# Attention scores of two heads interleaved on TensorE, with the value matmuls split in two parts around them

**Profiler page.** How to read it: one execution, slowest core, us unless ns; L and a number is a source line. 1 busy time by engine, 2 the same in 40 slices (tenths; PEclk the granted TensorE clock), 3 DMA queues, 4 the chain that set the end, 5 groups by cost and what they waited for, 6 DMA issues and landing times.

```text
span 1707.4 us, 30821 instructions
## 1 busy us (share of the span) xinstructions
PE 1391.3 (81%) x8722; PEld 1121.4 (66%) x8723; DVE 1072.3 (63%) x2939; ACT 687.3 (40%) x1742; POOL 479.6 (28%) x353
## 2 busy tenths in 40 slices
PE   1737999995479889898988989899946369999996
PEld 1626888884256667676666767667736358777775
DVE  5784444443277867777787778777856864444442
ACT  1202333333165556564555646555612113333331
POOL 5603777774000000000000000000016216666664
PEclk9999999998688989999999999999985559999998
DMA  6661444444253416070331507033025503343343
GB/s 207 194 201 38 75 75 74 73 74 104 97 99 99 75 38 136 0 152 20 100 72 49 123 2 170 0 99 49 1 68 178 152 24 63 63 66 65 63 68 44
DMA packets 103711, 143.17 MB, mean 84 GB/s; under 512 B 17520, under 2 KB 69360, under 8 KB 103664
## 3 DMA queue, kind: packets, MB, share of 16 engines
q1 hardware_dynamic: 71408, 87.46, 20.2%
q0 software_dynamic: 27648, 38.36, 14.0%
q10 hardware_dynamic: 4608, 16.78, 3.3%
HBM read 76.62 MB, written 65.94 MB: 83 GB/s over the span
## 4 chain that ended last, share of the span: by engine, by line
PE 61%; DVE 16%; issue 8%; ACT 7%; DMA 5%; POOL 1%; DVEq 1%; SPq 1%; POOLq 0%; ACTq 0%; PEldq 0%
PE psum L68 14%; PE psum L70 11%; PE psum L69 11%; PE psum L1253 7%; PE psum L1241 6%; PE psum L630 3%; ACT p_turned L1067 3%; PE psum L1190 3%; ACT p_rows L1057 2%; DVE xf L421 2%; PE psum L624 2%; PE psum L550 2%; DVE negmax L1142 1%; PE psum L544 1%; PE psum L1194 1%
## 5 line engine op out<-in xcount | busy, mean ns | idle before, releaser
L1057 ACT ACTIVATE p_rows<-psum,negmax 128x512 f32<-128x512 f32 (+3 forms) x512 | 261.7, 537 | 80.5 <-DVE negmax L1142 80.5
L1142 DVE TENSOR_REDUCE negmax<-psum 128x1 f32<-128x512 f32 (+3 forms) x512 | 209.9, 483 | 69.3 <-PE psum L1194 68.8
L654 ACT ACTIVATE h<-psum 128x512 f32<-128x512 f32 x144 | 86.1, 598 | 352.9 <-PE psum L70 352.9
L680 DVE TENSOR_TENSOR xt_lo<-psum,xt_hi 128x256 fp32r<-128x256 f32 x144 | 61.2, 425 | 221.7 <-ACT xt_hi L658 221.7
L958 POOL TENSOR_TENSOR a_rstd<-a_var,minus_half 128x4 f32<-128x4 f32 x8 | 8.1, 1013 | 663.3 <-DVE a_var L1119 663.3
L366 POOL DMA_INDIRECT xg<-moe_xf,ids x144 | 142.0, 986 | 164.1 <-DVE ids L530 107.9
L68 PE MATMUL psum<-w_hi,ht_lo 128*128 x576 | 173.9, 302 | 0.8 <-DVE ht_lo L684 0.4
L1241 PE MATMUL psum<-ident,p_rows 128*128 128x128 f32 x1280 | 165.7, 278 | 10.9 <-ACT p_rows L1057 7.8
L1155 DVE TENSOR_SCALAR p_rows<-p_rows,factor 128x128 f32<-128x128 f32 (+3 forms) x512 | 163.2, 383 | 4.5
L1241 PEld LDWEIGHTS psum<-ident,p_rows 128*128 128x128 f32 x1280 | 149.4, 144 | 23.3 <-ACT p_rows L1057 11.3
L69 PE MATMUL psum<-w_lo,ht_hi 128*128 x576 | 161.0, 280 | 0.0
(11 more groups left out here) (158 smaller groups left out, 3069.7 us busy)
## 6 DMA issues: line engine op xcount, KB each, us to landing
staged<-in_w ACTq DMA_DIRECT2D x32, 512.0 KB, 3.7
q_rows<-q_rows_d SPq DMA_DIRECT2D x64, 192.0 KB, 8.1
k_rows<-k_rows_d SPq DMA_DIRECT2D x64, 192.0 KB, 8.6
moe_xf<-xf SPq DMA_DIRECT2D x16, 512.0 KB, 3.9
q_rows_d<-xn_or_qk SPq DMA_DIRECT2D x24, 256.0 KB
k_rows_d<-xn_or_qk SPq DMA_DIRECT2D x24, 256.0 KB
x_rows<-in_x SPq DMA_DIRECT2D x4, 1024.0 KB, 14.2
x_after_first<-x_rows SPq DMA_DIRECT2D x4, 1024.0 KB, 8.8
```

What stands on the lines that cost most here:

```text
L1057: last = act.activation(m.rows_of(h)[:, IN_ROWS[i]:IN_ROWS[i] + (i + 1) * P], s[:, AT_QUERY[i]:AT_QUERY[i] + (i + 1) * P], ACT.Exp, bias=m ...
L1142: dve.tensor_reduce(m.negmax[:, i, h % GH:h % GH + 1], s[:, AT_QUERY[i]:AT_QUERY[i] + (i + 1) * P], AX.X, ALU.max, negate=True).then_inc(s ...
```

**Starting point.**

| | before |
|---|---|
| median of 3 runs | 1703.6 us |
| profiled execution, its own time | 1709.15 us |
| its span in the profile | 1707.4 us |
| attention stage shown here (560 to 1290 us): TensorE busy | 632.49 of 730.00 us |
| the same: VectorE busy | 551.98 us |
| the same: ScalarE busy | 391.27 us |
| the same: granted TensorE clock | 0.96 |

**Computes.**

```python
# B, T, C = 8, 512, 256; HEADS, D_K, D_V = 16, 16, 64
x = x + 0.5 * ffn(layernorm(x))          # 8 experts, top 2
def attn(x, Wq, Wk, Wv, Wo):             # x: layernorm(x)
    q, k, v = heads(x @ Wq), heads(x @ Wk), heads(x @ Wv)
    scores = einsum('bhqd,bhkd->bhqk', q, k) / sqrt(D_K)
    scores = where(causal, -inf, scores)
    ctx = einsum('bhqk,bhkd->bhqd', softmax(scores), v)
    return ctx.transpose(0, 2, 1, 3).reshape(B, T, HEADS * D_V) @ Wo
x = x + attn(layernorm(x))
x = x + 0.5 * ffn(layernorm(x))
```

**Modification.** In steps_of_batch, the score steps of heads h and h + 1 become one step that holds both PSUM sets and waits for both to be free. Its matmuls alternate between the two heads for each block of query rows, and the causal masks of both heads follow after all score matmuls, those of head h first. The value matmuls of a pair come in two parts: part 0 (key blocks 0 and 1, that is 512 and 384 query columns) at the end of the pair of heads before, after the turning of head h and ahead of the next scores; part 1 (key blocks 2 and 3, 256 and 128 columns) right after the scores and masks. Part 0 waits for the bank 6 of the pair before to be evicted and for the copy out of the set ahead. The steps of the other engines stay as they were.

```diff
--- before.py
+++ after.py
@@ -746,6 +746,9 @@
         others[7] += [("v", 1, 2, 0)]
     order = []
 
+    def following(u):
+        return [(0, u - 1)] if u else [] if first else [(-1, PAIRS - 1)]
+
     def turn(d, h, u):
         return [("turn", d, h), ("copy", d, h, u)]
 
@@ -754,14 +757,15 @@
         pair = [(0, u - 2)] if u >= 2 else [] if first else [(-1, u - 2 + PAIRS)]
         before = turn(0, h - 1, u) if u else [("skip",)] if first else turn(-1, HEADS - 1, u)
         early, late = others[u][:1], others[u][1:]
-        order += [("score", 0, h), ("score", 0, h + 1), *[("values", *p) for p in pair],
+        order += [("score", 0, h), *[("values", *p, 1) for p in pair],
                   ("max", 0, h), ("max", 0, h + 1), ("exp", 0, h), ("normal", 0, h), ("exp", 0, h + 1),
                   *early, *before, *[("high", *p) for p in pair], *[("low", *p) for p in pair],
-                  *late, ("normal", 0, h + 1), *turn(0, h, u), *adds.get(u, [])]
+                  *late, ("normal", 0, h + 1), *turn(0, h, u), *adds.get(u, []),
+                  *[("values", *p, 0) for p in following(u)]]
     if last:
         order += [*turn(0, HEADS - 1, PAIRS), ("skip",)]
-        for pair in (PAIRS - 2, PAIRS - 1):
-            order += [("values", 0, pair), ("high", 0, pair), ("low", 0, pair)]
+        order += [("values", 0, PAIRS - 2, 1), ("high", 0, PAIRS - 2), ("low", 0, PAIRS - 2)]
+        order += [("values", 0, PAIRS - 1, 0), ("values", 0, PAIRS - 1, 1), ("high", 0, PAIRS - 1), ("low", 0, PAIRS - 1)]
         order += [("out", 0, i, 0) for i in (2, 3)] + [("out", 0, i, 1) for i in range(TB)]
     return order
 
@@ -781,7 +785,11 @@
 
     n, other, at = 0, 0, {}
     for kind, *a in order:
-        if kind in HOLDS_SET:
+        if kind == "score":
+            at[(kind, *a)], at[(kind, a[0], a[1] + 1)] = n, n + 1
+            yield n, (kind, *a)
+            n += 2
+        elif kind in HOLDS_SET:
             at[(kind, *a)] = n
             yield n, (kind, *a)
             n += 1
@@ -892,7 +900,7 @@
         self.ctx_high = sem("ctx_high")
         self.ctx_split = sem("ctx_split")
         self.orders = [before_batches(), *[steps_of_batch(*x) for x in ((True, False), (False, False), (False, True))]]
-        self.held = [sum(s[0] in HOLDS_SET for s in o) for o in self.orders]
+        self.held = [sum((s[0] in HOLDS_SET) + (s[0] == "score") for s in o) for o in self.orders]
         self.used = [sum(s[0] in USES_BANK for s in o) for o in self.orders]
         assert all(h % 2 == 0 for h in self.held)
 
@@ -1183,17 +1191,21 @@
         pe.wait_ge(self.w_lo, W_CHUNKS)
         pe.wait_ge(self.const, self.CONSTS)
 
-        def score(s, q, k):
+        def scores(h):
 
             for i in LONGEST_FIRST:
-
-                read = nc.tensor.matmul(s[:, AT_QUERY[i]:AT_QUERY[i] + (i + 1) * P], q[:, i * P:(i + 1) * P],
-                                        k[:, 0:(i + 1) * P], start=i != 0, stop=False, skip_group_check=True)
-            for i in LONGEST_FIRST:
-                at = AT_QUERY[i] + i * P
-                last = nc.tensor.matmul(s[:, at:at + P], m.ident_b[:], m.hide_keys[:], start=False, stop=True,
-                                        skip_group_check=True)
-            return read, last
+                for k in range(2):
+                    read = nc.tensor.matmul(sets[k][:, AT_QUERY[i]:AT_QUERY[i] + (i + 1) * P],
+                                            head(m.q, h + k)[:, i * P:(i + 1) * P], head(m.k, h + k)[:, 0:(i + 1) * P],
+                                            start=i != 0, stop=False, skip_group_check=True)
+                    if i == LONGEST_FIRST[-1]:
+                        read.then_inc(self.rows_read, 1)
+            for k in range(2):
+                for i in LONGEST_FIRST:
+                    at = AT_QUERY[i] + i * P
+                    last = nc.tensor.matmul(sets[k][:, at:at + P], m.ident_b[:], m.hide_keys[:], start=False,
+                                            stop=True, skip_group_check=True)
+                last.then_inc(self.set_full, 1)
 
         def head(x, h):
             at = 64 * (h % 2)
@@ -1202,7 +1214,12 @@
         def walk(b, order):
             for n, (kind, *a) in numbered(order):
                 s = sets[n % 2]
-                if kind in HOLDS_SET and (b != 0 if isinstance(b, int) else True) or kind in HOLDS_SET and n >= 2:
+                if kind == "score":
+                    assert n % 2 == 0
+                    for half in range(2):
+                        if n or not isinstance(b, int) or b:
+                            pe.wait_ge(self.set_free[half], self.half_held(b) + n // 2)
+                elif kind in HOLDS_SET and (b != 0 if isinstance(b, int) else True) or kind in HOLDS_SET and n >= 2:
                     pe.wait_ge(self.set_free[n % 2], self.half_held(b) + n // 2)
                 if kind in USES_BANK:
                     self.wait_bank_free(pe, b, n)
@@ -1230,8 +1247,7 @@
                     _, h = a
                     if h % GH == 0:
                         pe.wait_ge(self.rows_in[h // GH], 64 * (b + 1))
-                    read, last = score(s, head(m.q, h), head(m.k, h))
-                    read.then_inc(self.rows_read, 1)
+                    scores(h)
                 elif kind == "turn":
                     d, h = a
                     pe.wait_ge(self.normal, HEADS * b + (HEADS * d + h + 1))
@@ -1241,20 +1257,21 @@
                             last = nc.tensor.transpose(s[:, key:key + P], m.rows_of(h)[:, query:query + P], c.ident[:])
                 elif kind == "values":
 
-                    d, pair = a
-                    number = PAIRS * b + (PAIRS * d + pair)
-                    if not isinstance(number, int) or number > 0:
-                        pe.wait_ge(self.ctx_split, number)
-                    if isinstance(b, int) and b == B - 1 and (d, pair) == (0, PAIRS - 1):
+                    d, pair, part = a
+                    if part == 0:
+                        number = PAIRS * b + (PAIRS * d + pair)
+                        if not isinstance(number, int) or number > 0:
+                            pe.wait_ge(self.ctx_split, number)
                         self.wait_set(pe, b, n - 2)
-                    for j in range(TB):
+                    for j in range(2 * part, 2 * part + 2):
                         for k in range(2):
                             at = (2 * pair + k) * DV
                             pv = nc.tensor.matmul(c.bank[6][k * DV:(k + 1) * DV, j * P:T],
                                                   m.v[:, j, at:at + DV],
                                                   m.turned_of(2 * pair + k)[:, AT_KEY[j]:AT_KEY[j] + (TB - j) * P],
                                                   start=j == 0, stop=j == TB - 1)
-                    pv.then_inc(self.pv_done, 1)
+                    if part == 1:
+                        pv.then_inc(self.pv_done, 1)
                 elif kind == "out":
                     d, i, half = a
                     half_pairs = PAIRS // HALVES
@@ -1266,7 +1283,7 @@
                 elif kind == "skip":
 
                     last = nc.tensor.transpose(s[:, 0:P], c.ident[:], c.ident[:])
-                if kind in HOLDS_SET:
+                if kind in HOLDS_SET and kind != "score":
                     last.then_inc(self.set_full, 1)
                 elif kind in USES_BANK:
                     last.then_inc(self.bank_full, 1)
```

**Forecast.** The prediction took the chain to run mostly through TensorE's program order before, and VectorE's delayed path to bank 7's eviction after. About 0.5 us over 64 pairs is 32 us, taken as 30: 1734 us, between 1708 and 1762.

**Outcome.** New time over old: 1.020, so slower.

The changed kernel takes 1735.8 us (median of 4 runs, 1735.24 to 1736.49) against 1706.7 us for the kernel before (4 runs): 1.020 times as long, 95% interval 1.016 to 1.024. The profiled execution took 1735.99 us, with a span of 1734.3 us.

What follows compares the result with a forecast made beforehand.

Steps and rivals of the forecast that it cites:

- TensorE saves about 0.9 us a pair: Attention, TensorE: both heads' scores overlap at about 0.84 us once, and value matmuls fill the copy wait; gain 0.9 us.
- The maxima start about 1.8 us later: Attention, VectorE: first head's scores begin only after the larger value part, so maxima start near 962.2, about 1.8 us later.
- 1.27 us of this is hidden by VectorE's slack, about 0.5 us a pair is left: Attention, VectorE's path to evicting bank 7: 0.78 + 0.49 = 1.27 us spare, leaving about 0.5 of 1.8 us a pair.
- From there the unchanged VectorE work leads to the eviction on which TensorE waits: Attention, after the maxima: unchanged VectorE and ScalarE work leads to the eviction freeing bank 7 for the next matmul.
- Pairs with batch statistics on VectorE lose nothing, pairs with less slack lose over 1 us: Attention, differences between pairs: no loss with batch statistics on VectorE, over 1 us with less slack.
- The other side: Attention: maxima start early enough that TensorE's order sets the pace; half of 0.9 us kept, about 1675 us; faster 0.11.

**Why the prediction was right.**

The main cause: in the changed kernel the first head's scores start later, so VectorE starts its row maxima 2.77 us after ScalarE begins to copy the turned probabilities of the last pair out of PSUM (1.11 us before). Through maxima, scaling and eviction this delays the moment at which bank 7, the PSUM bank of the projections, is free for TensorE's next matmul. A batch in which TensorE had its full clock, 2.4 GHz, throughout takes 100.68 us instead of 97.28, and the kernel 1735.8 instead of 1706.7 us. With the late maxima alone put into the kernel before, such a batch took 99.44 us.

1. *TensorE saves about 0.9 us a pair.* Right, 1.01 us in the pair that the forecast was read from, the first of a batch. The eight score matmuls of two heads, on input rows 0 to 47 and 64 to 111, take 0.79 us when they alternate, as four of one head did (0.84 us). From the copy's start to the end of the value matmuls TensorE needs 978.67 - 974.91 = 3.76 us instead of 964.10 - 959.33 = 4.77. The Trainium skill states in TensorEngine Tiling (Array Packing), Tiling Modes, that different tiles can run weight loads and matmuls in parallel; this trace agrees, by the 0.79 us.

2. *The maxima start about 1.8 us later.* Right: 1.66 us. The terms were the larger part of the value matmuls, which now runs ahead of the scores (1.62 us forecast, 1.65 measured), both heads' scores (0.84 and 0.79) and the first masks (0.33 and 0.34).

3. *1.27 us of this is hidden by VectorE's slack, about 0.5 us a pair is left.* Right in kind, with two sizes off that nearly cancel. In the pair that the forecast was read from, TensorE's next bank 7 matmul started 7.83 us after the copy instead of 7.23, so 0.60 of the 1.66 us came through and 1.06 us were hidden. The forecast had added VectorE's 0.78 us of idling ahead of the eviction and 0.49 us from the eviction's end to the end of TensorE's transposes; but the next matmul started 0.25 us after the eviction, before the transposes had ended. After the change the eviction has no idle time ahead of it, and TensorE idles 0.82 us for it.

   The average of 0.43 us a pair (3.40 us in a full-clock batch) is in part luck. Four pairs of a batch lose those 0.6 us whole, as the last one, which grew from 10.01 to 10.60 us. The pair that the forecast was read from grew by 0.07 us only: its second eviction stands behind a copy by VectorE that had another 0.62 us to spare, which the forecast left out.

   That the delay alone causes a loss was shown on the kernel before: with VectorE's maxima held until the second head's scores were there, and no other change, it took 1722.4 us (1.013 times, 1.010 to 1.016) and 99.44 us a batch. In the last pair the maxima then started 1.40 us later and the pair grew by 0.34 us, so there too about 1.06 us were hidden.

4. *From there the unchanged VectorE work leads to the eviction on which TensorE waits.* Right. With that eviction moved ahead of the scaling (1.45 us) and of the second head's exponentials, and with TensorE's program as changed, the kernel took 1704.3 us, 31 us less than the changed kernel and no slower than the kernel before (0.999 to 1.004 times). The same move in the kernel before cost 34 us, so it is not a better order by itself.

5. *Pairs with batch statistics on VectorE lose nothing, pairs with less slack lose over 1 us.* Right. From copy to copy, the pair with the statistics and the pair ahead of it take 24.57 us together, 24.73 before: the pair ahead loses 1.02 us, the pair with the statistics gives it back. The pair whose first bank 7 step is a projection of k grew from 10.66 to 11.73 us; there the chain runs from the maxima through ScalarE's exponentials of both heads to the eviction. Four of the other pairs lost 0.6 us each, one 0.07 us.

6. *The other side, that half of TensorE's gain is kept because its order still sets the pace (1675 us).* This failed at its condition: the maxima would have had to start within about 1.11 + 1.06 = 2.2 us of the copy (2.4 by the forecast's slack). Neither part of the change meets that. With the heads' scores one after the other, still behind the larger value part, they started at 2.75 us; with the value matmuls whole, and scores waiting for both PSUM sets, at 2.60 us. Those two kernels took 1726.1 and 1730.1 us, and 100.63 and 100.56 us a full-clock batch: no cost of alternation or split of its own shows there, but each of the two kernels has the delay, and with it the loss.

What was not foreseen: the transposes that turn a head's probabilities also wait in the changed kernel, 27.0 us in all, for exponentials that start later too. In the first pair of a batch this wait (0.33 us) is followed by the longer one for the eviction (0.82 us).

**What to carry to other kernels.**

Where two engines hand a bank to and fro, read on both sides who waits for the other, and by how much, before saving time on one of them; the saving counts only up to the other's slack. Filling a wait with other work is not free when the work that stood there started another engine's chain: ask what is first needed elsewhere, and issue that first. And whether an eviction should go ahead of other work depends on which side is last: the same move gave 31 us here and cost 34 us there.

**What the runs showed of the hardware.**

TensorE's granted clock falls in attention for short stretches, at places that differ between kernels. In the changed kernel's trace, behind a stretch in which TensorE was busy for 0.59 of 2.00 us, it fell to the lower of the two levels, 1.2 GHz:

```profile
1023.00:1025.00 2.00, 0.59 (x5) 0.35 (x4) 0.69 (x1) 0.60 (x1) 0.00 (x0) 1.00 0.00 0
1025.00:1027.00 2.00, 2.00 (x14) 1.85 (x12) 0.91 (x3) 0.60 (x1) 0.00 (x0) 0.63 0.00 0
1027.00:1029.00 2.00, 2.00 (x8) 0.58 (x8) 1.14 (x4) 1.24 (x1) 0.00 (x0) 0.51 0.00 0
```

There the 8 matmuls of the larger value part took 2.51 us instead of 1.65. The time at the lower level, in attention, sums to 41 us in the kernel before and 38 us in the changed one, so it is no part of the loss; but it ranged from 10 to 54 us over the kernels run here, which is why medians 10 us apart were compared by batches at full clock. The Trainium skill, in TensorE: Matmul & The Clock Gate, Terms, puts the penalty of throttled time at that time multiplied by 1 less the granted share. The kernel before agrees roughly: a batch with 3.3 us at the lower level took 98.76 us, 1.48 us more than the one without, where half of 3.3 would be 1.65.
